# Weight loads of a mixture-of-experts kernel issued in 512 KB and 1 MB parts between the loads of token rows

**Trace summary.** One profiled execution on the slowest core, in us unless ns is written; L12 is line 12 of the kernel. 1 busy time (PEld: TensorE's weight loads), 2 busy tenths in 40 slices (PEclk: granted clock), 3 DMA queues, 4 the chain that ended last, 5 costly groups with the idle time before them and its releaser, 6 DMA issues.

```text
span 6170.1 us, 98138 instructions
## 1 busy us (share of the span) xinstructions
PE 5998.3 (97%) x26930; PEld 4965.0 (80%) x26933; DVE 4068.3 (66%) x8906; ACT 2018.9 (33%) x3511; POOL 3068.5 (50%) x2744
## 2 busy tenths in 40 slices
PE   4998899999989999999999999999999999999999
PEld 3887788788878888888888888888888888878887
DVE  7885678755556656676666666666676666676564
ACT  6774222222222222232322323233233333243232
POOL 7772000265545555555555555555555555555554
PEclk9999999999999999999999999999999999999999
DMA  3444422433255545575555555655576667687443
GB/s 123 164 154 135 111 64 65 98 67 66 61 103 106 104 67 104 108 145 106 106 105 107 103 108 103 108 104 107 105 146 123 128 118 135 107 155 134 66 64 62
DMA packets 310790, 655.01 MB, mean 106 GB/s; under 512 B 88446, under 2 KB 121216, under 8 KB 310720
## 3 DMA queue, kind: packets, MB, share of 16 engines
q0 software_dynamic: 155296, 322.67, 31.5%
q1 hardware_dynamic: 155424, 331.54, 22.3%
HBM read 441.39 MB, written 210.34 MB: 106 GB/s over the span
## 4 chain that ended last, share of the span: by engine, by line
PE 84%; DMA 7%; POOL 3%; issue 3%; DVE 2%; ACT 1%; SPq 0%; DVEq 0%; POOLq 0%; ACTq 0%
PE bank L1194 28%; PE bank L1195 27%; PE bank L1196 27%; DMA out_dram<-row_out 3%; POOL slots L501 2%; DMA slots<-stage_picks,stage_rows 2%; PE bank L1189 1%; PE bank L1243 1%; DVE w_lo L771 1%; DMA idx_g<-slots 0%; DMA scr<-tokens,idx_q 0%; DMA scr<-tokens 0%; DVE bank L935 0%; DMA tile_sets<-set_i 0%; POOL w_raw L383 0%
## 5 line engine op out<-in xcount | busy, mean ns | idle before, releaser
L1196 PE MATMUL bank<-w_hi,xT_lo 128*128 128x512 f32 x5856 | 2284.9, 390 | 0.0
L1194 PE MATMUL bank<-w_hi,xT_hi 128*128 128x512 f32 x5600 | 2190.2, 391 | 39.8 <-DVE xT_lo L925 36.4
L1195 PE MATMUL bank<-w_lo,xT_hi 128*128 128x512 f32 x5600 | 2184.0, 390 | 0.0
L935 DVE STREAM_TRANSPOSE bank<-silu 32x128 f32<-32x128 f32 x5344 | 1725.5, 323 | 77.7
L433 POOL DMA_INDIRECT scr<-tokens,idx_q x1088 | 1143.6, 1051 | 482.1 <-issue 242.5
L1196 PEld LDWEIGHTS bank<-w_hi,xT_lo 128*128 128x128 f32 x5856 | 1103.1, 188 | 230.9
L1194 PEld LDWEIGHTS bank<-w_hi,xT_hi 128*128 128x128 f32 x5600 | 1055.0, 188 | 265.8 <-issue 47.6
L1195 PEld LDWEIGHTS bank<-w_lo,xT_hi 128*128 128x128 f32 x5600 | 1055.0, 188 | 217.6
L1194 PE MATMUL bank<-w_hi,hT 128*128 128x512 f32 x2928 | 1144.9, 391 | 9.1 <-issue 4.5
L1195 PE MATMUL bank<-w_lo,hT 128*128 128x512 f32 x2928 | 1141.2, 390 | 0.0
L957 DVE TENSOR_TENSOR silu<-bank,silu 128x512 f32<-128x512 f32 x334 | 230.2, 689 | 1348.9 <-PE bank L1196 1257.3
(11 more groups left out here) (196 smaller groups left out, 4151.1 us busy)
## 6 DMA issues: line engine op xcount, KB each, us to landing
w_raw<-in_L_ffn_w_gate_dram SPq DMA_DIRECT2D x128, 512.0 KB, 10.3
w_raw<-in_L_ffn_w_up_dram SPq DMA_DIRECT2D x128, 512.0 KB, 15.3
w_raw<-in_L_ffn_w_down_dram SPq DMA_DIRECT2D x128, 512.0 KB, 8.8
scr<-tokens SPq DMA_DIRECT2D x64, 512.0 KB
out_dram<-row_out POOLq DMA_DIRECT2D x64, 512.0 KB, 14.0
scr<-tokens,idx_q POOLq DMA_INDIRECT x1088, 2.8
scr<-in_x_dram SPq DMA_DIRECT2D x32, 512.0 KB, 6.0
out_dram<-row_out SPq DMA_DIRECT2D x32, 512.0 KB, 8.4
```

The costliest lines, as they stand in the source:

```text
L935: last = v.transpose(bank[5][q * QP:(q + 1) * QP, :].rearrange("p (k r j) -> p k r j", k=IB, r=QB)[:, :, r], silu[r * QP:(r + 1) * QP, q * ...
L1194: pe.matmul(dst, xs[0], ws[0], start=first, stop=False)
L1195: pe.matmul(dst, xs[0], ws[1], start=False, stop=False)
L1196: return pe.matmul(dst, xs[1], ws[0], start=False, stop=last)
```

**Starting point.**

| what | before |
|---|---|
| time, median of 3 | 6173.22 us (6171.49 to 6185.44) |
| profiled execution | 6171.55 us, its span 6170.1 us |
| granted TensorE clock, mean | 0.993 |
| TensorE busy | 5998.3 us (97%) |
| VectorE, ScalarE, GpSimd busy | 66%, 33%, 50% |
| store of normalised rows, SyncE, 512 KB | 6.9 us from issue to landing (median of 32) |
| loads of shared gate, up, down, 512 KB parts | 10.0, 17.1, 11.2 us to landing (medians of 8) |

**Reference program.**

```python
def _L0_ffn_ref(hidden_states, router_w, ...):       # T = 4096 tokens, H = 1024
    x = hidden_states.reshape(-1, H)
    scores = sigmoid(x @ router_w)                    # 32 experts, 8 groups, top 8 picked
    ...                                               # top_k_index, tkw (weights of the picks)
    xs = repeat(x, K, axis=0)[sort_idx]               # rows sorted by expert
    gate = ragged_dot(xs, w_gate, group_sizes)        # I = 512
    up   = ragged_dot(xs, w_up, group_sizes)
    down = ragged_dot(silu(gate) * up, w_down, group_sizes)
    routed = (down[unsort].reshape(T, K, H) * tkw[..., None]).sum(axis=1)
    shared = silu(x @ sw_gate) * (x @ sw_up) @ sw_down   # SI = 1024
    return routed + shared

x = x + attention(layernorm(x), ctx)                  # quantised to fp8 in blocks, then a product
x = x + _L0_ffn_ref(layernorm(x), ...)
```

**Patch.** SyncE's program issues the same loads in another order. The first shared set's gate and up, eight 512 KB parts in one run at step 35, become two parts in each of steps 35 to 38. Its down, four parts at step 40, becomes two parts in each of steps 40 and 41. The second shared set, twelve parts in a run ahead of the rows of tile 2, becomes one part behind the rows of each of twelve tiles; so does the first picked expert, twelve parts that came in two runs around the row load of tile 34 (of the 64). `by_quarters`, `shared_set` and `picked_set` take the list of quarters; nothing else is changed.

```diff
-                if s == TT + 3:
+                if TT + 3 <= s < TT + 7:
                     sp.wait_ge(s_cT, 2 * TT)
-                    shared_set(0, 0, shared_w[0])
-                    shared_set(0, 1, shared_w[1])
+                    c, half = divmod(s - TT - 3, 2)
+                    shared_set(c, 0, (2 * half, 2 * half + 1))
                 if s == TT + 5:
                     sp.wait_ge(s_norm_st, 16)
                     load_rows(0)
-                if s == TT + 8:
+                if TT + 8 <= s < TT + 10:
                     sp.wait_ge(s_qT, 2 * TT)
-                    shared_set(0, 2, shared_w[2])
+                    half = s - TT - 8
+                    shared_set(2, 0, (2 * half, 2 * half + 1))
                 if s == TT + 9:
                     sp.wait_ge(s_norm_st, 32)
                     next_rows(0, 1)
             sp.wait_ge(s_norm_st, 16 * TT)
-            for c in range(3):
-                shared_set(1, c, shared_w[c])
-            with sp.Fori(1, TT - 1) as t:
+            spread = 3 * QB
+            for t in range(1, 1 + spread):
                 next_rows(t, t + 1)
-            next_rows(TT - 1, 0)
-            next_rows(TT, 1)
-            for c in range(2):
-                picked_set(0, c, picked_w[c])
-            next_rows(TT + 1, 2)
-            picked_set(0, 2, picked_w[2])
-            with sp.Fori(TT + 2, SHT - 1) as t:
+                c, q = divmod(t - 1, QB)
+                shared_set(c, 1, [q])
+            with sp.Fori(1 + spread, TT - 1) as t:
+                next_rows(t, t + 1)
+            for t in range(TT - 1, TT + 1 + spread):
+                next_rows(t, t + 1 - TT)
+                if t > TT:
+                    c, q = divmod(t - TT - 1, QB)
+                    picked_set(c, 0, [q])
+            with sp.Fori(TT + 1 + spread, SHT - 1) as t:
                 next_rows(t, t + (1 - TT))
```

More of the change, by code:

```diff
@@ L255, in chunk, with by_quarters, shared_set, picked_set @@
                 return w_raw[:, c, :].rearrange("p (k n) -> p k n", n=s)
-            def by_quarters(c, rows):
+            shared_w, picked_w = (sw_gate, sw_up, sw_down), (w_gate, w_up, w_down)
+            def by_quarters(c, rows, qs=range(QB)):
                 of = rows.rearrange("(q k i) n -> q i k n", q=QB, i=QP)
-                for q in range(QB):
+                for q in qs:
                     sp.dma_start(chunk(c, I if c < 2 else H)[q * QP:(q + 1) * QP], of[q]).then_inc(s_raw[c], 16)
-            def shared_set(s, c, src):
+            def shared_set(c, s, qs=range(QB)):
+                src = shared_w[c]
                 if s > 0:
                     sp.wait_ge(s_wlo[c], PARTS * s)
[L266 to L271, removed]
+                by_quarters(c, src[:, s * I:(s + 1) * I] if c < 2 else src[s * I:(s + 1) * I, :], qs)
+            def picked_set(c, e, qs=range(QB)):
+                src = picked_w[c]
                 sp.wait_ge(s_wlo[c], e * PARTS + PARTS * SH)
-                by_quarters(c, src.rearrange("e k n -> (e k) n")[bass.ds(e * src.shape[1], src.shape[1]), :])
+                by_quarters(c, src.rearrange("e k n -> (e k) n")[bass.ds(e * src.shape[1], src.shape[1]), :], qs)
             def load_rows(i):
@@ L283, in next_rows @@
                 load_rows(i)
-            shared_w, picked_w = (sw_gate, sw_up, sw_down), (w_gate, w_up, w_down)
             def ctx_load(c):
@@ L346, in _ @@
                 for c in range(3):
-                    picked_set(e, c, picked_w[c])
+                    picked_set(c, e)
         @block.gpsimd
```

**Estimate beforehand.** The prediction took TensorE to bound the kernel, stalled where small transfers wait behind weights on SyncE's queue. Its terms, 13 + 6 + 8 + 3 = 30 us saved, gave 6143 us, range 6128 to 6162 us.

**After the run.** About level: a run takes 0.31% less time than it did.

The kernel after took 6153.91 us (median of 7, 6151.92 to 6157.48) against 6172.55 us before (median of 7). The ratio is 0.9969, 95% interval 0.996 to 0.9978: 18.6 us less. The forecast was 6143 us, 30 us less.

What follows compares the result with a forecast made beforehand.

Steps and rivals of the forecast that it cites:

- Gate and up in four steps: Stage one from step 35: 1 MB instead of 4 MB ahead of the store of normalised rows saves 13 us.
- about 2 us may stay in each: Steps 35 to 38: each now carries 1 MB, so about 2 us of ScalarE's wait may remain per step.
- the low clock: At step 35 the clock falls to 0.72; some 4 us of it, with 16 us idle, gives 13 saved.
- Down in two steps: Step 40: 2 MB of down precede a store, a 9.74 us wait; halving what stands ahead saves about 6 us.
- The rows of tile 2: Tile 2's rows land 21.33 us after issue; issued first they cost nothing, saving 8 us with the clock's recovery.
- The picked expert: Around tile 32: the picked weights cost TensorE little; 3 us counted as saved.
- The rival path: Twelve spread parts lengthen GpSimd's slot-write halts, delaying the first picked tile: 6184 us, past 6192 with doubled waits; chance 0.04.

**Why the gain came, and why it was 18.6 us and not 30.**

**The main cause.** TensorE had idled because three small transfers stood behind runs of 2 to 6 MB of weights on SyncE's queue. With stage one's runs cut to 1 MB parts, and nothing else, the kernel took 6166.5 us against 6174.1; with the second shared set in parts behind the row loads, and nothing else, 6163.4 against 6173.6. Together, 7.6 + 10.2 = 17.8 us by the medians, they make up the measured gain, 6172.55 to 6153.91 us, though by the intervals of their ratios each is only known to be 1 to 12 and 4 to 16 us.

The prediction added up four terms. The sizes measured below are offsets: the start of the same instruction in the trace after, less its start before, and how that changes from one point to the next. Steps are those of stage one's pipeline, tiles those of the 64 shared tiles.

**Gate and up in four steps: the step that failed.** The prediction counted 13 us, as "about 2 us may stay in each" of four steps. It measured 8.1, and 6.9 and 6.8 in two other kernels with the same code there (stage one alone changed; all changed but the picked expert). The store of normalised rows lands 4.4 us after its issue when only a residual load stands ahead of it, 21.2 us behind 4 MB, and 11.0, 11.0, 14.0 and 10.2 us behind 1 MB in the four steps. ScalarE then waited 2.76, 3.26, 5.12 and 0.97 us, 12.1 in all and not 8. The long one is the step where the row load of tile 0 stands there too; that step had a wait of 2.50 us before, so 18.24 + 2.50 = 20.7 us of waits became 12.1. TensorE idled 10.9 us in these steps instead of 20.1.

The prediction had also put some 4 us down to the low clock, to come back in part; instead TensorE was busy 78.3 us with the same matmuls, against 77.1. Around the two longest of its halts the granted clock was low again: 0.62 from 550 to 555 us and 0.57 from 570 to 575, means of full speed (2.4 GHz) and half (1.2 GHz), where the kernel before had one such fall, 0.50 from 535 to 550. So 15.5 us won at the first step shrank to 8.1 by step 40.

The Trainium skill, "DMA: Bandwidth & Descriptors", section "Queues, rings and completion order", says that each DMA engine takes the descriptors of a ring in their order. The traces agree: 11.0 us with 1 MB ahead, 4.4 us without. A kernel with the same parts behind the store, not ahead of it, took 6142.2 us where the kernel before took 6174.1, 11.7 less than after, and gate and up measured 17.3 us in it: order was most of what was left.

**Down in two steps: 6 us forecast, 2.4 measured (3.7 and 3.9 in the same two kernels).** The store landed 8.9 us after its issue instead of 12.3, and the wait fell from 9.74 to 5.95 us, 3.8, and not to less, as half of 2 MB still stood ahead. The second half and tile 1's rows then stood ahead of the next store, which added a wait of 1.33 us. TensorE's halt stayed, only shorter: it is busy 0.66 us of the ten from 616 us, and from the residual load of step 40 to tile 0's product it idles 9.4 us instead of 12.7. With the parts behind the store this term measured 9.5 us.

**The rows of tile 2: 8 us forecast, 8.4 measured at tile 1, 7.3 by tile 30.** The size was right, the reason incomplete. Of the 8.7 us of idle time that the prediction read there, 2.2 stand before TensorE's matmuls of tile 1 and are there in the kernel after too; 6.4 went. The prediction had it that rows issued first cost nothing. When the row load alone was moved ahead of the run, the kernel took 6178.3 us against 6174.1: tile 3's rows landed 29.4 us after their issue instead. It takes the parts as well.

**The picked expert: 3 us forecast, 0.6 measured.** It won 6.3 us at tile 33 and lost 1.4, 1.8 and 2.5 us at tiles 36, 40 and 44, where a weight part took 12 us to issue and the row load ahead of it came late. With this set alone in two runs again, both the gain and the losses are gone and the time is the same, 6154.7 us.

**The rival path.** The strongest case for a slower kernel was that spread parts would lengthen the halts of GpSimd's slot writes, and so delay the first picked tile. They did not: those waits fell from 77.1 to 38.7 us, and GpSimd's load of the first picked tile's slots started 18.0 us earlier (1667.84 us against 1685.84), so the gain passed on. Why the waits fell is not shown. They were 80.6 us with the picked expert alone in two runs again, but 44.0 with only stage one changed, where it comes in two runs too.

Sum of the offsets: 8.1 + 2.4 + 7.3 + 0.6 = 18.4 us, against 13 + 6 + 8 + 3 = 30. The trace after starts 1.0 us late at step 35, so 17.4 are left at tile 62; its span is 17.7 us shorter. Three of the four terms were counted too high and none too low; the 30 us lie outside the interval measured, 14 to 25.

**What to carry to other kernels.**

On a queue that serves in order, ask what stands ahead of the transfer that an engine waits for: cutting a run in four leaves a quarter of it there, once in each step, while issuing the waited-for transfer first takes most of the wait away (here 11.7 us more, with two waits left). Moving one small load ahead of a bulk run only hands the wait to the next small load; the bulk has to be cut into parts that go between them, here 512 KB behind each row load. Follow a gain along the events behind it, since a wait that goes at one step may come back in smaller pieces in the next.

**What the runs showed of the hardware.**

Some row loads in stage two start late, in the kernel before too, where 8 of 62 do, most of them four tiles apart: the packets begin 4.5 us after the issue at 1241.6 us and 6.1 us at 1305.6, against 1.4 us for most. Before, TensorE does not wait for these two: it is busy 60.00 of 60 us from 1230 us and 130.00 of 130 from 1290. With a weight part right behind a late load, the part's issue takes longer than the usual 2 us or so: 4.6, 7.5 and 4.9 us in three cases of the second shared set, and 12 us in three of the picked expert; SyncE's timeline, kernel after:

```profile
1205.38 1.79 SPq L263 DMA_DIRECT2D w_raw<-in_L_ffn_w_gate_dram  x1
...
1219.73 12.04 SPq L263 DMA_DIRECT2D w_raw<-in_L_ffn_w_gate_dram  x1
...
1285.78 12.18 SPq L263 DMA_DIRECT2D w_raw<-in_L_ffn_w_up_dram  x1
...
1354.53 12.04 SPq L263 DMA_DIRECT2D w_raw<-in_L_ffn_w_down_dram  x1
```

At the first of the three, the line at 1219.73, the DMA engines moved 35 GB/s from 1219 to 1224 us, with the row load issued and the weight part being issued, against 143 GB/s in the stretch from 1210 us, and VectorE waited 4.41 us for the rows. Stretches, then VectorE's timeline, kernel after:

```profile
1210.00:1215.00 5.00, 5.00 (x23) 4.14 (x23) 4.78 (x16) 0.00 (x0) 3.87 (x4) 1.00 0.71 143
...
1219.00:1224.00 5.00, 5.00 (x24) 4.14 (x23) 0.03 (x1) 0.60 (x1) 3.93 (x4) 1.00 0.25 35
```

```profile
1239.24 1.25 DVE L922 STREAM_TRANSPOSE scr<-scr 128x1024 f32<-128x1024 f32 x1 [4.41 <-DMA scr<-tokens]
```

So little moved although two transfers were due. What held them, the runs do not show: it stays open.
